# A fused attention and feed-forward kernel: probabilities transposed by DMA as fp16 halves, rotary arithmetic on POOL alone

## What was changed

The probabilities are no longer transposed by TensorE. ScalarE writes the scaled upper halves of a pair of heads as fp16 into `prob16`, VectorE the lower halves, and one DMA with a transpose, issued by SyncE, moves both halves of both heads (twelve blocks of 128x128, 384 KB) into `pT16`; the product with V waits for it to land. The factor P_SCALE goes into the inverse row sums, in an instruction of its own. POOL does not normalise any more. In the rotary step POOL now multiplies by the sines too, and every one of the ten tiles of a group has its halves swapped by DMA. The orders of the engines' programs are moved accordingly. `tanh_y`, used in the last feed-forward group, lies over `prob`. The diff, cut to its core:

```diff
@@ -117,14 +117,14 @@
...
         rowinv = sb("rowinv", [P, HPG, 2], F32)
-        pT_hi = sb("pT_hi", [P, HPG, 384], F16)
-        pT_lo = sb("pT_lo", [P, HPG, 384], F16)
+        prob16 = sb("prob16", [P, 2, 2, 2, 384], F16)
+        pT16 = sb("pT16", [P, 2, 2, 2, 384], F16)
         aT_hi = sb("aT_hi", [P, 2, HPG, S], F16)
...
         hT_lo = sb("hT_lo", [P, 2, 4, S], F16)
-        tanh_y = sb("tanh_y", [P, 2, 512], F32)
+        tanh_y = prob[:, :, :].rearrange("p h n -> p (h n)")[:, 0:1024].rearrange("p (s n) -> p s n", n=512)
         const = sb("const", [P, 1536], F32)
...
@@ -210,7 +208,7 @@
...
-        SWAPS = (4, 3)
+        SWAPS = (5, 5)
...
@@ -219,10 +217,9 @@
...
             v = 2 if i >= V_AFTER else 0
-            swapped = {(0, 0): 1, (2, 0): 2, (3, 0): 3, (2, 1): 1, (3, 1): 2}.get((b, p))
             return Tile(False, g, b, p, FILLS * g + 8 + 4 * i + v, READS * g + 6 + 6 * i + v, 2,
                         1 if i in (0, V_AFTER) else 2, 10 * g + 2 + i,
-                        None if swapped is None else SWAPS[p] * g + swapped)
+                        SWAPS[p] * g + b + 1)
...
@@ -317,6 +314,15 @@
...
+            def transpose_prob(g, b, p):
+                sp.wait_ge(p_lo_done, 16 * g + 4 * b + 2 * p + 2)
+                sp.sem_inc(sp_tick)
+                sp.wait_ge(pv_done, 8 * g + 2 * b + p - 1 + A_PV)
+                sp.sem_inc(sp_tick)
+                sp.dma_start_transpose(pT16[:, p, :, :, :].rearrange("p s h (j n) -> p (s h j) n", n=P),
+                                       prob16[:, p, :, :, :].rearrange("p s h n -> p (s h n)")
+                                       ).then_inc(pT_landed[p], 16)
+
             load_k_scale(0)
...
@@ -337,9 +345,15 @@
...
                 for b in range(UNITS):
+                    if b == 0:
+                        transpose_prob(g, 0, 0)
                     for i, t in enumerate(unit_tiles(g, b, last)):
-                        if t and t.swaps is not None:
+                        if i == 1:
+                            transpose_prob(g, b, 1)
+                        if t:
                             swap(t)
+                        if b > 0 and i == 0:
+                            transpose_prob(g, b, 0)
                         if not last:
...
@@ -347,6 +361,9 @@
...
                         load_w2(0)
+                if not last:
+                    swap(tail_tiles(g)[0])
+                    swap(tail_tiles(g)[1])
             with sp.Fori(0, GROUPS - 1) as g:
...
@@ -387,6 +404,9 @@
...
             def rope_sum(t):
+                pool.wait_ge(swap_landed[t.p], 32 * t.swaps + 32)
+                nc.gpsimd.tensor_tensor(rope_sin[:, t.p, :], rope_sin[:, t.p, :], sin_t, ALU.mult
+                                        ).then_inc(sin_done, 1)
                 pool.wait_ge(cos_done, t.rot + 1)
...
@@ -401,16 +421,6 @@
...
                 nc.gpsimd.tensor_tensor(lo, rot[:, t.p, :], hi, ALU.subtract).then_inc(rope_lo, 1)
-
-            def normalise(g, b):
-                pool.wait_ge(inv_done, 8 * g + 2 * b + 1)
-                pool.sem_inc(pool_tick)
-                for h in (0, 1):
-                    nc.gpsimd.tensor_scalar(prob[:, h, 0:128], prob[:, h, 0:128], rowinv[:, h, 0:1], P_SCALE,
-                                            ALU.mult, ALU.mult)
-                    nc.gpsimd.tensor_scalar(prob[:, h, 128:384], prob[:, h, 128:384], rowinv[:, h, 1:2], P_SCALE,
-                                            ALU.mult, ALU.mult).then_inc(prob_done[0], 1)
-
...
@@ -460,12 +469,8 @@
...
                         split_lo_b(g, (2, 3))
-                    if b == 1:
-                        normalise(g, b)
                     if prev_b:
                         rope_cos(prev_b)
-                    if b > 1:
-                        normalise(g, b)
                     if not last:
...
@@ -490,7 +495,6 @@
...
                     rot_lo(tc)
-                    normalise(g + 1, 0)
                     scale_chunk(g + 1, 4)
...
@@ -575,19 +579,15 @@
...
-            def pT_split_hi(g, b, h):
-                act.wait_ge(pT_done, 16 * g + 4 * b + h + 1 + A_PT)
-                act.wait_ge(pv_done, 8 * g + 2 * b + h // 2 - 1 + A_PV)
-                nc.scalar.activation(pT_hi[:, h, :], ps_t[h % 2][:, 0:384], ACT.Copy, scale=1.0 if h < 2 else P_SCALE
-                                     ).then_inc(pT_hi_done, 1)
-
-
-            def normalise(g, b, heads=(2, 3)):
-                act.wait_ge(inv_done, 8 * g + 2 * b + 2)
-                for h in heads:
-                    nc.scalar.activation(prob[:, h, 0:128], prob[:, h, 0:128], ACT.Copy, scale=rowinv[:, h, 0:1])
-                    nc.scalar.activation(prob[:, h, 128:384], prob[:, h, 128:384], ACT.Copy, scale=rowinv[:, h, 1:2]
-                                         ).then_inc(prob_done[1], 1)
+            def prob_hi(g, b, p):
+                act.wait_ge(inv_done, 8 * g + 2 * b + p + 1)
+                act.wait_ge(pv_done, 8 * g + 2 * b + p - 1 + A_PV)
+                for i in range(2):
+                    h = 2 * p + i
+                    nc.scalar.activation(prob16[:, p, 0, i, 0:128], prob[:, h, 0:128], ACT.Copy,
+                                         scale=rowinv[:, h, 0:1])
+                    nc.scalar.activation(prob16[:, p, 0, i, 128:384], prob[:, h, 128:384], ACT.Copy,
+                                         scale=rowinv[:, h, 1:2]).then_inc(p_hi_done, 1)
...
@@ -707,13 +707,9 @@
...
                 ta, tb = unit_tiles(g, 0, last)
-                pT_split_hi(g, 0, 0)
-                normalise(g, 0, (3,))
-                pT_split_hi(g, 0, 1)
+                prob_hi(g, 0, 1)
                 rot_hi(q_tile(g, 1, 0))
                 split_hi_b(g, (0,))
-                pT_split_hi(g, 0, 2)
-                pT_split_hi(g, 0, 3)
                 split_hi_b(g, (1,))
...
@@ -741,18 +737,15 @@
...
                         split_hi_w1(0, (2, 3))
-                    pT_split_hi(g, b, 0)
-                    pT_split_hi(g, b, 1)
+                    prob_hi(g, b, 0)
                     next_chunks(g, b, last, 0)
...
                         first_partial(tb)
-                    normalise(g, b)
+                    prob_hi(g, b, 1)
                     if prev_b:
...
                     aT_split_hi(g, b, 0)
-                    pT_split_hi(g, b, 2)
-                    pT_split_hi(g, b, 3)
                     next_chunks(g, b, last, 2)
...
@@ -870,22 +863,6 @@
...
-            def rope_sin_product(t, rows=(0, 64)):
-                out, whole = rope_sin[:, t.p, :], part[:, t.p, :]
-                if t.swaps is not None:
-                    dve.wait_ge(swap_landed[t.p], 32 * t.swaps + 32)
-                    nc.vector.tensor_tensor(out, out, sin_t, ALU.mult).then_inc(sin_done, 1)
-                    return
-                dve.wait_ge(proj_read, t.read + 3 * t.steps)
-                dve.wait_ge(rope_done, t.rot - 1)
-                if 0 in rows:
-                    nc.vector.scalar_tensor_tensor(out=out[0:64, :], in0=whole[64:128, :], scalar=-1.0,
-                                                   in1=sin_t[64:128, :], op0=ALU.mult, op1=ALU.mult)
-                if 64 in rows:
-                    nc.vector.scalar_tensor_tensor(out=out[64:128, :], in0=whole[0:64, :], scalar=-1.0,
-                                                   in1=sin_t[0:64, :], op0=ALU.mult, op1=ALU.mult
-                                                   ).then_inc(sin_done, 1)
-
             def v_split_lo(g, m):
...
@@ -896,8 +873,6 @@
...
                 dve.wait_ge(score_done, e + 1)
-                dve.sem_inc(dve_tick)
-                dve.wait_ge(pT_done, e - 3 + A_PT)
                 dve.sem_inc(dve_tick)
...
@@ -907,18 +882,22 @@
...
             def inverse_sums(g, b, p):
+                own = slice(2 * p, 2 * p + 2)
                 dve.wait_ge(exp_done, 16 * g + 4 * b + 2 * p + 2)
-                nc.vector.reciprocal(rowinv[:, 2 * p:2 * p + 2, :], rowsum[:, 2 * p:2 * p + 2, :]).then_inc(inv_done, 1)
-
-            def pT_split_lo(g, b, h):
-                dve.wait_ge(pT_hi_done, 16 * g + 4 * b + h + 1)
-                if h < 2:
-                    nc.vector.tensor_tensor(pT_lo[:, h, :], ps_t[h % 2][:, 0:384], pT_hi[:, h, :], ALU.subtract
-                                            ).then_inc(pT_lo_done, 1)
-                else:
-                    nc.vector.scalar_tensor_tensor(out=pT_lo[:, h, :], in0=ps_t[h % 2][:, 0:384], scalar=P_SCALE,
-                                                   in1=pT_hi[:, h, :], op0=ALU.mult, op1=ALU.subtract
-                                                   ).then_inc(pT_lo_done, 1)
+                nc.vector.reciprocal(rowinv[:, own, :], rowsum[:, own, :]).then_inc(inv_step, 1)
+                dve.wait_ge(inv_step, 8 * g + 2 * b + p + 1)
+                nc.vector.tensor_scalar(rowinv[:, own, :], rowinv[:, own, :], P_SCALE, None, ALU.mult
+                                        ).then_inc(inv_done, 1)
+
```

(91 more changed lines are left out.)

## The computation

```python
xn = _layernorm(x)                                    # x: (4, 256, 512) f32
q = rope(xn @ dequant(q_codes, q_scales))             # 32 heads of 128
k = rope(xn @ dequant(k_codes, k_scales))             # 8 heads of 128, each for 4 query heads
v = xn @ dequant(v_codes, v_scales)
scores = jnp.einsum('bhqd,bhkd->bhqk', q, k) * scale + mask[None, None]
attn = jax.nn.softmax(scores, axis=-1)                # causal, 256 x 256
out = jnp.einsum('bhqk,bhkd->bhqd', attn, v)
s = out @ dequant(o_codes, o_scales)
g = silu(gelu(xn @ inter_w + inter_b) @ output_w + output_b)
x = x + s * g
```

## Baseline

| | us |
|---|---|
| time, median of 3 runs (830.37 to 831.07) | 830.95 |
| span of the profiled execution | 828.1 |
| PE busy | 737.4 (89%) |
| DVE busy | 625.1 (75%) |
| ACT busy | 514.3 (62%) |
| POOL busy | 476.3 (58%) |
| DMA queue q1, share of 16 engines | 25.0% |

### One profiled run, no edit

How to read it: one execution, slowest core, us unless ns; L and a number is a source line. 1 busy time by engine, 2 the same in 40 slices (tenths; PEclk the granted TensorE clock), 3 DMA queues, 4 the chain that set the end, 5 groups by cost and what they waited for, 6 DMA issues and landing times.

```text
span 828.1 us, 18576 instructions
## 1 busy us (share of the span) xinstructions
PE 737.4 (89%) x5408; PEld 475.1 (57%) x5408; DVE 625.1 (75%) x1542; ACT 514.3 (62%) x1373; POOL 476.3 (58%) x461
## 2 busy tenths in 40 slices
PE   3769988998899799979987998799888999999996
PEld 3445565556456555655564556455655666666663
DVE  6778878987898698979878997898797534333366
ACT  4467746875586568467746874687478644545442
POOL 4788777876867677867777676867786000000000
PEclk9989999999999999999999999999999999999999
DMA  9304320422242023304330422142012111111002
GB/s 329 103 14 112 88 84 20 135 59 67 71 109 74 28 76 114 89 1 110 86 84 1 140 64 76 39 140 63 27 27 78 52 51 51 52 52 51 0 26 77
DMA packets 32569, 60.47 MB, mean 73 GB/s; under 512 B 6528, under 2 KB 6656, under 8 KB 31488
## 3 DMA queue, kind: packets, MB, share of 16 engines
q1 hardware_dynamic: 32368, 59.81, 25.0%
q10 hardware_dynamic: 144, 0.07, 0.0%
HBM read 43.08 MB, written 2.10 MB: 55 GB/s over the span
## 4 chain that ended last, share of the span: by engine, by line
PE 31%; issue 22%; DVE 19%; POOL 13%; ACT 13%; DVEq 1%; DMA 1%; ACTq 0%; POOLq 0%; SPq 0%
DVE part L869 6%; PE ps_proj L1150 4%; PE ps_proj L1152 3%; PE ps_proj L1151 3%; POOL rot L392 3%; POOL b_stage L369 3%; DVE rope_sin L877 2%; ACT prob L558 2%; POOL rot L387 2%; ACT part L550 2%; PE ps_proj L1177 2%; POOL qT_lo L403 2%; ACT prob L556 2%; PE ps_o L1377 2%; PE ps_pv L1379 2%
## 5 line engine op out<-in xcount | busy, mean ns | idle before, releaser
L869 DVE SCALAR_TENSOR_TENSOR part<-ps_proj,q_scale,part 128x256 f32<-128x256 f32 x384 | 162.3, 477 | 23.0 <-ACT part L550 21.3
L1177 PE MATMUL ps_proj<-xnT_hi,wa_hi 128*128 128x256 f16 x512 | 126.1, 279 | 27.8 <-DVE part L869 13.0
L1178 PE MATMUL ps_proj<-xnT_lo,wa_hi 128*128 128x256 f16 x512 | 125.2, 277 | 0.0
L387 POOL TENSOR_TENSOR rot<-part,const 128x512 f32<-128x512 f32 x80 | 114.7, 1438 | 7.8 <-DVE part L869 6.0
L392 POOL TENSOR_TENSOR rot<-rot,rope_sin 128x512 f32<-128x512 f32 x80 | 103.8, 1297 | 19.6 <-DVE rope_sin L877 15.8
L403 POOL TENSOR_TENSOR qT_lo<-rot,qT_hi 128x512 f16<-128x512 f32 x64 | 75.9, 1187 | 52.6 <-ACT qT_hi L569 52.6
L1250 PE MATMUL ps_o<-wb_hi,aT_hi 128*128 128x512 f16 x252 | 95.9, 381 | 5.6 <-DVE aT_lo L926 2.1
L569 ACT ACTIVATE qT_hi<-rot 128x512 f16<-128x512 f32 x64 | 40.3, 629 | 90.3 <-POOL rot L392 90.0
L1252 PE MATMUL ps_o<-wb_hi,aT_lo 128*128 128x512 f16 x252 | 95.5, 379 | 0.0
L1251 PE MATMUL ps_o<-wb_lo,aT_hi 128*128 128x512 f16 x252 | 95.5, 379 | 0.0
L1177 PEld LDWEIGHTS ps_proj<-xnT_hi,wa_hi 128*128 128x128 f16 x512 | 50.8, 99 | 59.9 <-DVE part L869 32.1
(11 more groups left out here) (131 smaller groups left out, 2106.6 us busy)
## 6 DMA issues: line engine op xcount, KB each, us to landing
code_ring<-codes SPq DMA_DIRECT2D x80, 256.0 KB, 3.7
rope_sin<-part SPq DMA_DIRECT2D x112, 128.0 KB, 2.3
scale_buf<-scales SPq DMA_DIRECT2D x40, 256.0 KB, 4.2
a_stage<-w SPq DMA_DIRECT2D x4, 1024.0 KB, 4.8
b_stage<-w SPq DMA_DIRECT2D x4, 1024.0 KB, 4.9
xres<-x SPq DMA_DIRECT2D x4, 512.0 KB, 5.5
out<-xres SPq DMA_DIRECT2D x8, 256.0 KB, 2.0
const<-consts SPq DMA_DIRECT2D x1, 704.0 KB, 8.0
```

The lines of the kernel that those rows point to most:

```text
L387: nc.gpsimd.tensor_tensor(rot[:, t.p, :], part[:, t.p, :], cos_t, ALU.mult).then_inc(cos_done, 1)
L869: nc.vector.scalar_tensor_tensor(out=part[:, t.p, c], in0=ps_proj[k % 2][:, c], scalar=scale, in1=part[:, t.p, c], op0=ALU.mult, op1=ALU.a ...
L1177: nc.tensor.matmul(ps_proj[k % 2][:, o], w, xnT_hi[:, k, c], start=True, stop=False)
L1178: last = nc.tensor.matmul(ps_proj[k % 2][:, o], w, xnT_lo[:, k, c], start=False, stop=True)
```

## Expected

No engine was taken as full; added latency before the product with V, with TensorE running in order, was to decide. 108 us lost, 65 back: about +43, some 6 more for POOL: 880 us, range 838 to 950.

## On the chip

New time over old: 1.2199, so slower.

The changed kernel takes 1012.75 us (1009.65 to 1017.58) beside 830.96 us before: 1.2199 times as long, 95% interval 1.2163 to 1.2235. The attention part alone grew.

The account below looks back on a forecast made before the run.

Parts of the forecast that it names:

- VectorE gets lighter: VectorE, attention groups, 503 of 590 us busy: loses sine products and lower halves from PSUM, gains 256 smaller products; gets lighter.
- about 1.5 us: VectorE's residues for each pair of heads, before the transfer and the product with V: about 1.5 us.
- one wait of 3.5 us in each of 31 units: TensorE before the product with V: the path is 3 to 4 us longer, one pair per unit shows it, 108 us lost.
- 4 to 6 us: The transposing transfer of 384 KB before the product with V: estimated at 4 to 6 us; a 128 KB swap lands in 2.3.
- some 6 us: Added to the forecast for POOL, which gains the sine products and waits for every swap: some 6 us.
- forecast 479: POOL's busy time in the attention groups: normalisation removed, 97 us of sine products added, 437 becomes 479 us.
- 531 of 590 us: POOL's 479 us plus 52.6 of waits for ScalarE's upper halves; POOL alone leaves a gain of 20 to 50 us at most.
- The 65 us that the removed transposes were to give back: TensorE without 372 transposes: about 50 us of wall time plus idle time before them, at most 70; 65 entered the sum.

## Looking back

### Why the prediction was wrong

The main cause of the loss is VectorE; half of the 182 us goes back to it. The changed path gives it four residue instructions (the lower fp16 halves of the probabilities) and a small multiplication for each pair of heads, ahead of the work that TensorE needs next, and these wait for POOL. Four residues take 1.40 us while POOL idles and 3.50 us while it works. The accumulation behind them, the sum of the output tile of the unit before, then comes late. TensorE stands 4.77 us in 21 units (100.2 us), and its next 12 matmuls take 5.4 us in place of 2.77, at half the clock (0.50 in place of 1.00). Leaving the residues out gives 94 us back (918.26 us). 91 come back with all the arithmetic in place (921.65 us) when the accumulation goes ahead of the residues, two of four heads stay in PSUM and the small multiplication goes to ScalarE.

- **Direction: right.** Slower was forecast, at 880 us with a range of 838 to 950; the time is 1012.75. The forecast loss was 49 us, the measured one 182.
- **The step that failed: "VectorE gets lighter", and the residues at "about 1.5 us" for a pair of heads.** No row stood behind the 1.5 us; it is about their length beside an idle POOL (1.40). In the changed kernel they take 2 x (799 + 545) ns = 2.7 us in the mean and 3.5 in a unit looked at. With the multiplication (881 ns in the mean, 169 beside an idle POOL) the new instructions fill 219 us; the sine products and lower halves that left VectorE had filled 171 (55.3 + 32.7 + 20.7 + 31.4 + 30.8). VectorE went from 503 to 538 us busy. At their lengths beside an idle POOL the new ones would fill some 110 us, an estimate from the trace (62 pairs at 1.63 us, and the multiplication at 0.17), and VectorE would have got lighter: the forecast lacked the waits for POOL.
- **The sign of it stood in the trace before.** VectorE's sine product, with both inputs in SBUF, took 675 to 1676 ns for one shape, while the accumulation, which reads PSUM, kept to about 682. That spread was there to be followed up, and was not.

```profile
L877 DVE TENSOR_TENSOR rope_sin<-rope_sin,const x56: 675/968/1676, 27.1 to 633.4; 128x512 f32<-128x512 f32 x56
```

- **The trace and the skill agree here.** The page "SBUF — State Buffer" of the Trainium skill says in the section "Who interferes with whom" that a VectorE instruction with two SBUF inputs contends with a GpSimd one that reads SBUF and that `tensor_scalar` can contend too, and in "SBUF: two separate sides" that the one that starts first holds the shared ports for its whole length while the other is blocked. In this case, the same residues take 337 ns with one input in PSUM and 811 with both in SBUF, and each of the 47 multiplications of 128x4 that took over 200 ns ended 0.03 us after an instruction of POOL.
- **Where the wait would show: wrong.** The sum charged one wait of 3.5 us in each of 31 units, 108 us, at the product with V, for the transfer. The trace has 18.6 us there and 100.2 at the output projection, where with the slow clock behind it a unit loses 4.77 + 2.6 us. In VectorE's order the accumulation of the unit before stood behind the residues. With that order mended alone the kernel took 980.79 us; the wait moved to the transfer (71.3 us) and to the partial sums of the projections (74.3), because the residues and their stretch were still ahead of both.
- **The transfer: about the right size, lesser role.** 4 to 6 us were estimated and 3.7 measured. When the product with V did not wait for its own unit's transfer at all, on top of the mended order, the kernel took 973.14 us, 8 less, which is hardly clear of the spread of single runs. Sending each transfer twice cost 79 us (1091.56). So it has little slack in the changed kernel, but taking the wait away does not help while VectorE binds.
- **The rotary part: forecast at some 6 us, and too small.** POOL's load came out near the forecast (462.5 us busy, forecast 479). The sine products on POOL and all swaps by DMA, put on the kernel before, took 887.77 us, 58 more: TensorE's waits for the rotated queries grew from 10.3 to 41.6 us. That kernel has POOL's normalisation (53 us) as well, which the forecast had taken off, so the 58 us do not measure the 6. But in the kernel with the three remedies POOL holds 34% of the chain that ended last, in place of 18%. The forecast compared POOL's load (531 of 590 us) with the stretch and named the wait for every swap, but charged only some 6 us for all of it, the sine product in the chain of each tile included.
- **TensorE's clock: not in the sum.** In the attention groups it fell from 0.99 to 0.87; the matmuls that stayed took 79 us longer (555 busy against 532 less 55.9 of transposes). A wait of several microseconds thus also made the work behind it longer, as the 5.4 us in place of 2.77 show.
- **The 65 us that the removed transposes were to give back** were not isolated in a run. Whatever they gave lies inside the 213 us that the new path of the probabilities cost with the rotary part as before (1042.93 us).

What stays open: with the three remedies together the kernel still takes 921.65 us, 92 above the one before. Its chain runs mostly through POOL's rotary products, and 40.8 us of waits for transfers are left; how these two share the rest was not separated. How much of the 94 us of the residues is their own work and how much their wait for POOL was not separated by a run either; in the trace they are busy 165 us, of which some 65 are above their length beside an idle POOL.

### What to carry to other kernels

Before work moves to VectorE, ask where its inputs lie: what took 0.54 us for 384 columns when it was read from PSUM beside POOL took 1.34 us in the mean once both inputs were in SBUF, and the length beside an idle POOL (here 1.40 of 3.50 us for four) is only the lower bound. An engine that runs in order passes such a stretch on to all that stands behind it, so look for the next thing that TensorE needs in that queue, not only for the consumer of the new step. When a wait is taken away and the time hardly moves, as here by 8 us of 981, another engine is the bound, and its queue is the one to read.

### What the hardware showed that was not expected

- A RECIPROCAL of 128x4 on VectorE kept to 160 to 178 ns, while a TENSOR_SCALAR of the same 128x4, right behind it and in SBUF too, took between 169 and 1292 ns, 1190 in the median.
- All 58 of the 128x128 residues that took 715 to 1432 ns ended 145 to 152 ns after an instruction of POOL did; with POOL idle throughout, the same instruction took 335 to 351.
- A transposing transfer of 384 KB from SBUF to SBUF lands 3.7 us after its issue in the median (3.6 to 6.1). In the same run a plain one of 128 KB within SBUF takes 2.4, and plain ones of 256 KB from HBM 3.1 and 4.2, so no cost of the transposition shows. Its entry in SyncE's queue is 1.44 us long in the median, where the two plain halves of a swap take 0.47 and 0.59.
- After TensorE had idled 4.78 us, the granted clock was 0.50 over the next 5.4 us of matmuls.
